# First rotary projections wait for their own weights alone, the key and query norms are inverted eight tiles at a time, and GpSimd clears the padded keys

### Which function is being tuned?

```
mod = (silu(c) @ wmod).reshape(4, 6, 1, 128)        # scale, shift, gate of the two parts
h = layernorm(x) * (1 + ca) + sa
x = x + ga * attn(h)                                # stage A
h = layernorm(x) * (1 + cb) + sb
x = x + gb * stack(h)                               # stage B, 6 layers

attn:  ct_q = x @ Wd_q + b;  query = ct_q @ Wu_q + b + rope(ct_q @ Wq_r + b)
       ct_kv = x @ Wd_kv + b; key = ct_kv @ Wu_k + b + rope(x @ Wk_r + b); value = ct_kv @ Wu_v + b
       softmax(query key^T / scale) value @ Wo + b
layer: q, k, v = split(shift_tokens(x) @ Wqkv)
       q, k = l2norm(q) * q_scale, l2norm(k) * k_scale
       q = q cos s + rotate_half(q) sin s;  k = k cos / s + rotate_half(k) sin / s
       sim = 8 q k^T in windows of 32 (own and the one before), masked;  x = softmax(sim) v @ Wo + x
       x = (a * gelu(gate)) @ W2 + b2 + x,  a, gate = layernorm(shift_tokens(x)) @ W1 + b1
```

### What does the change do?

1. "rope" on PE and DVE waits for nine loads in `s_a`. `selg` gets a semaphore of its own, for which only GpSimd's copy waits.
2. The norm steps are done for a pair, so for eight tiles at once. square_sums of both groups go into PSUM bank 2, those of the queries to the first two rows of each block of 32 and those of the keys, accumulated on top, to the next two. Copy, transposes, bound, Ln, Exp and Newton steps follow behind the key group alone, with 64 elements a partition in place of 32. The product with `rqs` now stands behind the keys' low part. norms, norm_rows and scale have one PSUM bank (3).
3. The eight pieces of `kz` are cleared by GpSimd, in one block in front of the last layer norm of stage A. ACT clears `pxT` later.

```diff
+    if engine == "gpsimd":
+        for m in range(HP):
+            put(0.02 * m - 0.1, "clear", m)
     if engine == "scalar":
-        for m in range(HP):
-            put(0.5 * m + 1.2, "clear", m)
+        put(6.0, "clear_probs")
...
-        for kind in ("square_sums", "norms", "norm_parts") + ("norm_rows",) * (g % 2):
+        for kind in ("square_sums",) + ("norms", "norm_parts", "norm_rows") * (g % 2):
...
-    bank_n = ring("n", (2, 3))
+    bank_n = ring("n", (3,))
     for step in plan["tensor"]:
...
-        if step[0] in ("square_sums", "norms", "norm_rows", "scale"):
+        if step[0] in ("norms", "norm_rows", "scale"):
             bank_n.fill(*step)
...
-                pe.wait_ge(s_a, 16 * 10)
+                pe.wait_ge(s_a, 16 * 9)
...
-                pe.wait_ge(*bank_n.free(*step))
+                pe.wait_ge(s_nsq, g // 2)
+
+                sums = pairsel[:, 0:SC] if g % 2 else pairsel[:, 2:2 + SC]
                 for j in range(GT):
-                    m = engine.matmul(bank_n.bank(*step)[SC * j:SC * (j + 1), :], pairsel[:, :], sq[:, (GT * g + j) % NSQ, :],
-                                      start=True, stop=True)
-                m.then_inc(bank_n.fills(*step), 1)
+                    m = engine.matmul(bank(2)[SC * j:SC * (j + 1), :], sums, sq[:, (GT * g + j) % NSQ, :], start=g % 2 == 0,
+                                      stop=g % 2 == 1, skip_group_check=True)
+                m.then_inc(s_squares, 1)
...
-        engine.dma_start(selg_raw, a["selg"].rearrange("p n w g m -> p (n w g m)")).then_inc(s_a, 16)
+        engine.dma_start(selg_raw, a["selg"].rearrange("p n w g m -> p (n w g m)")).then_inc(s_selg_raw, 16)
...
-                pool.wait_ge(s_parts, 2 * (n // TT) + 1)
+                pool.wait_ge(s_qnorm, n // TT + 1)
...
-                if g % 2:
-                    pool.wait_ge(s_fill_p, 5)
-                    engine.tensor_tensor(rn_t, rn_t, rn_y, ALU.mult).then_inc(s_newton, 1)
...
+                engine.tensor_tensor(t_k, t_k, y_k, ALU.mult).then_inc(s_newton, 1)
...
+                engine.tensor_copy(r_hi.bitcast(F32R), t_k).then_inc(s_newton, 1)
...
+                engine.tensor_tensor(r_lo, t_k, r_hi, ALU.subtract).then_inc(s_parts, 1)
+                pool.wait_ge(s_weigh, TT * (g // 2 - NRQ + 1))
+                engine.tensor_tensor(rqs[:, g // 2 % NRQ, :, :].rearrange("p t (k r) -> p t k r", r=2), t_q, y_q,
+                                     ALU.mult).then_inc(s_qnorm, 1)
```

More of the change, by code:

```diff
@@ L581, in newton @@
     def newton(g):
[L583 removed]
+        return g // 2 * 5
     def tensor(engine):
@@ L1173, in scalar @@
                     engine.copy(xs_hi[rows, f % NXS, WIN + late:], rT[rows, f % B, 0:T - late]).then_inc(s_xhi, 1)
-            elif kind == "clear":
-                m_, = k
+            elif kind == "clear_probs":
                 act.wait_ge(*late_a)
                 act.wait_ge(s_fill_p, 1)
[L1178 to L1182, removed]
+                cells = pxT[:, :, :, :, :, :].rearrange("p n s w k q -> p (n s w k q)")
+                engine.copy(cells, zeroc[:, :].broadcast_to([P, cells.shape[1]])).then_inc(s_pxT_clear, 1)
             elif kind == "heads":
@@ L1191, in scalar @@
                 g, = k
-                if g:
-                    act.wait_ge(*bank_n.full("norms", g - 1))
+                if g % 2 == 0:
+                    continue
+                if g > 1:
+                    act.wait_ge(*bank_n.full("norms", g - 2))
                 act.wait_ge(s_selr, 1)
-                act.wait_ge(*bank_n.full(*step))
-                engine.copy(nsq[:, :], bank_n.bank(*step)).then_inc(bank_n.empties(*step), 1)
+                act.wait_ge(s_squares, g + 1)
+                engine.copy(nsq[:, :], bank(2)).then_inc(s_nsq, 1)
             elif kind == "norms":
@@ L1363, in gpsimd @@
                 engine.memset(rn2[:, :, :], 0.0).then_inc(s_fill_p, 1)
+            elif kind == "clear":
+                m_, = k
+                pool.wait_ge(*late_a)
+                engine.memset(kz[:, m_, :, :], 0.0).then_inc(s_fill_d, 1)
             elif kind == "selr":
@@ L1430, in gpsimd @@
                 pool.wait_ge(s_newton, newton(g) + 3)
-                if g % 2:
-                    pool.wait_ge(s_fill_p, 5)
-                    engine.tensor_tensor(rn_t, rn_t, rn_y, ALU.mult).then_inc(s_newton, 1)
[L1434 to L1443, removed]
+                pool.wait_ge(s_fill_p, 5)
+                engine.tensor_tensor(t_k, t_k, y_k, ALU.mult).then_inc(s_newton, 1)
+                pool.wait_ge(s_newton, newton(g) + 4)
+                if g >= 2:
+                    pool.wait_ge(*bank_n.full("norm_rows", g - 2))
+                engine.tensor_copy(r_hi.bitcast(F32R), t_k).then_inc(s_newton, 1)
+                pool.wait_ge(s_newton, newton(g) + 5)
+                engine.tensor_tensor(r_lo, t_k, r_hi, ALU.subtract).then_inc(s_parts, 1)
+                pool.wait_ge(s_weigh, TT * (g // 2 - NRQ + 1))
+                engine.tensor_tensor(rqs[:, g // 2 % NRQ, :, :].rearrange("p t (k r) -> p t k r", r=2), t_q, y_q,
+                                     ALU.mult).then_inc(s_qnorm, 1)
             elif kind == "values":
@@ L1610, in constants @@
                                                two(np.cos(fr) * inv), two(np.sin(fr) * inv * s2)[over]], axis=1))
-    pairsel = np.zeros((P, SC), f)
-    pairsel[0:64, 0] = 1
-    pairsel[64:, 1] = 1
+    pairsel = np.zeros((P, SC + 2), f)
+    pairsel[0:64, 2] = 1
+    pairsel[64:, 3] = 1
     c["pairsel"] = pairsel
```

36 lines of the change are left out of this document (19 added, 17 removed).

### What did one profiled run look like?

The page is one execution under the profiler, slowest core; times in us unless marked ns, Lnnn a source line. Parts: engine busy times, 40 slices in busy tenths (PEclk is TensorE's granted clock), DMA queues, the critical chain, the costliest instruction groups (busy, mean ns, idle before and its releaser), DMA issues.

```text
span 1909.0 us, 49896 instructions
## 1 busy us (share of the span) xinstructions
PE 1786.2 (94%) x19311; PEld 1231.6 (65%) x19311; DVE 1623.7 (85%) x2743; ACT 1201.6 (63%) x2155; POOL 1296.1 (68%) x1684
## 2 busy tenths in 40 slices
PE   8999998799899999899999999999999999999997
PEld 3555454467667667676766676666666766777765
DVE  5887785799888988898898889987988899889983
ACT  2566667566566656666675666666756666667665
POOL 5212122787788777787787888778877777887762
PEclk8999999899999999999999999999999999999999
DMA  2000011455545554555545555554555455555553
GB/s 76 1 6 1 7 43 45 150 179 169 179 160 181 178 168 157 161 180 179 175 165 175 175 172 181 175 165 159 177 186 164 164 176 177 177 174 180 184 163 91
DMA packets 190743, 275.66 MB, mean 144 GB/s; under 512 B 23278, under 2 KB 87340, under 8 KB 190252
## 3 DMA queue, kind: packets, MB, share of 16 engines
q1 hardware_dynamic: 189004, 270.48, 43.3%
q10 hardware_dynamic: 1504, 2.00, 0.3%
HBM read 72.11 MB, written 52.43 MB: 65 GB/s over the span
## 4 chain that ended last, share of the span: by engine, by line
PE 33%; DVE 33%; POOL 13%; issue 11%; ACT 8%; DMA 1%; SPq 0%; ACTq 0%; POOLq 0%; DVEq 0%
DVE turned L977 12%; DVE kz L997 8%; PE psum L594 4%; POOL u L1418 3%; DVE rd L1013 3%; PE psum L832 3%; PE psum L665 3%; DVE smax L1004 3%; PE psum L791 3%; PE psum L688 3%; PE psum L679 3%; PE psum L802 2%; PE psum L596 2%; PE psum L595 2%; ACT L1071 2%
## 5 line engine op out<-in xcount | busy, mean ns | idle before, releaser
L977 DVE SCALAR_TENSOR_TENSOR turned<-psum,vecs,tabs 128x1024 f32<-128x1024 f32 x384 | 487.0, 1269 | 29.9 <-POOL u L1418 17.9
L1189 ACT ACTIVATE sq<-psum 128x512 f32<-128x512 f32 x384 | 227.6, 593 | 118.4 <-PE psum L596 117.2
L1407 POOL TENSOR_TENSOR sdiff<-sdiff,rqs 128x512 f32<-128x512 f32 x192 | 201.2, 1048 | 117.9 <-DVE sdiff L1009 117.2
L1418 POOL TENSOR_TENSOR qT<-turned,swapped 128x512 f32<-128x512 f32 x192 | 243.0, 1288 | 39.4 <-PE psum L770 39.4
L1418 POOL TENSOR_TENSOR u<-turned,swapped 128x512 f32<-128x512 f32 x192 | 241.9, 1282 | 39.8 <-DMA swapped<-turned 36.7
L997 DVE TENSOR_TENSOR kz<-u,psum 64x512 f32<-64x512 f32 x384 | 257.3, 670 | 7.7 <-PE psum L758 5.0
L791 PEld LDWEIGHTS psum<-pxT,v 128*64 128x64 f32 x6144 | 195.2, 138 | 75.7 <-issue 68.6
L1389 POOL TENSOR_TENSOR px<-px,rd 128x512 f32<-128x512 f32 x192 | 201.9, 1051 | 37.7 <-DVE rd L1015 35.6
L791 PE MATMUL psum<-pxT,v 128*64 128x64 f32 x6144 | 221.2, 225 | 5.1 <-DMA pxT<-scratch 2.2
L770 PE MATMUL psum<-kz,qT 128*32 128x128 f32 x6144 | 212.6, 276 | 6.0 <-DVE kz L997 5.8
L594 PE MATMUL psum<-xs_hi,wqk_hi 128*128 128x512 f32 x384 | 176.7, 460 | 40.7 <-DVE turned L977 40.6
(11 more groups left out here) (187 smaller groups left out, 3600.5 us busy)
## 6 DMA issues: line engine op xcount, KB each, us to landing
swapped<-turned SPq DMA_DIRECT2D x384, 256.0 KB, 2.9
scratch<-pt SPq DMA_DIRECT2D x192, 256.0 KB, 2.1
pxT<-scratch SPq DMA_DIRECT2D x384, 128.0 KB, 2.9
v<-v SPq DMA_DIRECT2D x192, 192.0 KB, 2.5
w_raw<-in_wqkv SPq DMA_DIRECT2D x36, 256.0 KB, 3.3
v<-v SPq DMA_DIRECT2D x144, 64.0 KB, 2.1
wo<-in_wo SPq DMA_DIRECT2D x12, 256.0 KB, 3.3
w_raw<-in_w SPq DMA_DIRECT2D x12, 170.5 KB, 2.5
```

The costliest lines, as they stand in the source:

```text
L977: engine.scalar_tensor_tensor(out=turned[:, n % NROT, :, :], in0=both, scalar=vec(("ks" if which else "qs", i)), in1=tabs[:, 2 * which:2 * ...
L1189: engine.activation(sq[:, n % NSQ, :], bank(n % 2), ACT.Square).then_inc(s_sq, 1)
L1407: engine.tensor_tensor(sdiff[:, :, :], sdiff[:, :, :], r_, ALU.mult).then_inc(s_weigh, 1)
L1418: engine.tensor_tensor(u[:, n % GT, :] if which else qT[:, m_, :], turned[:, n % NROT, 0, :], swapped[:, n % NSWAP, :], ALU.add).then_inc( ...
```

### How long did it take before?

| what | us |
|---|---|
| median of 3 runs (1908.01 to 1910.38) | 1909.49 |
| the profiled execution | 1910.79 |
| its span from first to last instruction | 1909.0 |
| PE busy / PE weight loads busy | 1786.2 / 1231.6 |
| DVE busy | 1623.7 |
| POOL busy | 1296.1 |
| ACT busy | 1201.6 |

### Did it help?

Faster: a run takes 0.69% less time than it did.

The changed kernel takes 1900.43 us (median of 8 runs, 1897.36 to 1905.11), the kernel before in the same sessions 1911.52 (1907.37 to 1917.98). The ratio is 0.9931, 95% interval [0.9913, 0.9949]: 0.7% faster. Forecast were 0.5% and about 1900 us, in a range that holds the time. The medians themselves differ by 11.1 us; the ratio's 0.7% is 13 us. The profiled execution after has a span of 1897.4 us, 11.6 less than the one of before.

A forecast was written before the change was run, and what follows sets the result against it. No engine bounds it: a chain of waits through PE, DVE, GpSimd and ACT, repeated 24 times, does. -1.65 - 2.2 - 13.8 + 9.8 - 1.7 = -9.5 us, from 1909.49 to about 1900; range 1895 to 1905.

The forecast's parts named there:

- Part 1 (-1.65 us): Start of stage A: first rotary product no longer waits for selg, starts near 13.4 us; bounds 1.0 and 1.8 gained.
- E (-13.8): FFN's GELU on ACT: query group's Ln and Exp vanish, third GELU sooner; -13.8 us, bounds -5 and -19.
- the 0.75 forecast: FFN's GELU stretch: third GELU starts 0.75 us sooner, in 17 of 25 passes.
- C (+9.8): GpSimd from px to u: wider Newton steps and earlier rqs delay turned 0.41 us, 24 times; bounds +5 and +17.
- the 0.6 that the forecast named as its sign: DVE's turned would wait 0.6 us for GpSimd's u in place of 0.24.
- B (-1.7): Longest DVE stretch of the cycle: query group's bound vanishes, 0.07 us in each of 24 cycles; bounds 0 and -3.6.
- The sentence on what GpSimd saves in the query group's place: GpSimd's time saved on the query group's steps lies at 1117 us, where it isn't awaited, so no gain counted.
- One bank (0): Scale waits about 0.2 us for kz at two tiles a cycle, counted 0, bounds 0 and +19; costly-bank rival, chance 0.12.
- Part 3 (-2.2): Border of the stages: moving ACT's clears gains 2.2 us, bounds -1 and -4.
- its three effects: At the border: DVE's wait for a square 1.25, Ln 0.35, rnT 0.7 us; together 2.3, less 0.15 for wider steps.

The follow-up runs named there:

- Part 1 alone: Kernel before with only the change that rope waits for nine loads and selg has its own semaphore: 0.9975 [0.9959, 0.9991].
- The two runs with more on ACT and on PE: Changed kernel plus, ahead of the GELU, two small ACT squares: 0.9913 against before; or the last gate piece's first PE product done three times: 0.9968.
- Part 3 alone: Kernel before with only the kz clears moved to GpSimd and ACT's clear of pxT later: 0.9979 [0.9963, 0.9995].

### Why was the prediction right, step by step?

**Part 1 (-1.65 us): the mechanism is right, the size too small, and its trace is noisy.** The product starts at 13.34 (forecast 13.4). The lead grows to 3.0 us by the first exponentials (53.19 before, 50.16 after). In this pair PE was granted a clock of 1.00 from 14 to 20 us where it had 0.67. That is not the rule: in the second trace of the changed kernel it was granted 0.53 there, without standing idle, and its first exponentials start at 52.66. Part 1 alone measured 0.25% less, 4.8 us, in an interval of 2 to 8. In the first pair of traces the fall of the clock at 146 us took the lead away again.

**Part 2, E (-13.8): right in mechanism, a little too large.** The table's wait is gone, PE's gate products set the GELU, and the third product of DVE comes 0.39 sooner behind the last gate, which with PE's 0.35 is the 0.75 forecast. The two runs with more on ACT and on PE show who holds it: 0.4 us on ACT cost nothing, 0.46 on PE cost all. The interval between two starts of `turned` that holds this stretch goes from 7.90 to 7.21 us, 0.69 less, in 16 of the 22 cycles; in the five that cross into the next layer it is next to nothing. Over all 22 it is 11.6 us in the first pair of traces and 10.8 in the second.

**Part 2, C (+9.8): right in size.** From `px` to the end of `u` GpSimd took 7.16 us and takes 7.54, 0.38 more (forecast 0.41). The rows of the groups after:

```profile
L1433 POOL TENSOR_TENSOR rq<-rq 128x64 f32<-128x64 f32 x48 | 15.4, 321 | 18.5 <-ACT rq L1205 18.4
...
L1448 POOL TENSOR_TENSOR rqs<-rq 128x32 f32<-128x32 f32 x48 | 12.8, 267 | 0.0
```

Two of the widened operations cost 66 and 68 ns more (321 and 322 for 255 and 254), the third 25, together 0.16 us, as forecast. DVE's idle time before `turned` rose only from 0.24 to 0.37, not to the 0.6 that the forecast named as its sign. But idle time is not the price. The `turned` ahead of this one started, before,

```profile
1102.47 1.24 DVE L977 SCALAR_TENSOR_TENSOR turned<-psum,vecs,tabs 128x1024 f32<-128x1024 f32 x1
```

so the next followed after 4.14 us; now it follows after 4.49 (1093.56 to 1098.05), 0.35 later. DVE too comes later, since it waits 0.34 in place of 0.20 us for PE at `rT`: PE's product there stands behind the transposes of `rn`, and `rn` comes 0.14 later from the widened Newton steps. With `rqs` as a later step:

```profile
1098.53 1.24 DVE L983 SCALAR_TENSOR_TENSOR turned<-psum,vecs,tabs 128x1024 f32<-128x1024 f32 x1
1102.81 1.28 DVE L983 SCALAR_TENSOR_TENSOR turned<-psum,vecs,tabs 128x1024 f32<-128x1024 f32 x1 [0.24 <-POOL u L1426]
```

which is 4.28 us: 0.21 of the 0.35 come from `rqs`, and 0.14 from the wider steps.

**Part 2, B (-1.7): too small.** The interval that holds the query group's bound goes from 3.70 to 3.59 us, 0.11 less, and a cycle has two such groups. That is 0.22 a cycle, 4.8 us in the 22; the forecast counted one bound and half of its length. The three terms together, -0.69 + 0.35 - 0.22 = -0.56, are what an undisturbed cycle gains, within 0.02 (63.26 to 62.72).

**Part 2, what the forecast left out: one cycle stood for all 24.** I took the cycle at 1062 to 1128 us for all of them, though the lengths of the others, 57.8 to 67.6, stood in the trace. The sentence on what GpSimd saves in the query group's place, that it lies where it isn't awaited, has held: the intervals where these steps stood on the chain did not change. What the forecast had no term for are cycles in which the swap lands late. The three from tile 72 on gained 2.2, 1.5 and 3.0 us in the first pair of traces. That is 5.2 us more than three undisturbed cycles gain, and close to the difference between the 5.7 us forecast for the cycles and the 11 to 12 measured. Other cycles went the other way, those from tile 152 and 344 by 1.1 and 1.4 us. In the first of them the chain runs through GpSimd's split of weights (`w_lo`) and on to its next `u`; that cause was read from the chain and not tried.

**One bank (0): right.** Scale waits 0.10 to 0.12 us at two tiles of most cycles (forecast 0.2). The rotation of banks for which the Trainium skill speaks ("Perfetto Trace Analysis", Optimizing Tensor Performance, Matmuls) is worth at most 4 us for a product whose reader is ahead anyway (1.0005, interval 0.9989 to 1.002), and 107 us for one whose bank is shared with a late reader: here the runs decide both ways.

**Part 3 (-2.2): right,** with 3.1 us at the border, inside its bounds of 1 to 4; 4.3 in the one trace of it alone. Of its three effects only `rnT`'s, 2.17 us sooner, was followed in the trace.

**Not in the forecast:** the last cycle and the tail are 2.4 to 3.5 us longer in the traces after. Most of that is PE's clock, as 30 us near the end show in before, after, and after's second trace (clock third from the end):

```profile
1876.00:1906.00 30.00, 23.82 (x204) 17.92 (x202) 10.69 (x28) 13.71 (x29) 5.30 (x11) 0.94 0.22 65
1865.00:1895.00 30.00, 21.78 (x161) 15.99 (x159) 9.03 (x24) 13.12 (x29) 5.15 (x11) 0.89 0.21 61
1870.00:1900.00 30.00, 22.04 (x156) 16.62 (x154) 9.03 (x24) 12.60 (x28) 4.23 (x10) 0.83 0.17 54
```

Of 30 us these granted clocks take 1.8, 3.3 and 5.1: 1.5 and 3.3 us more after than before. Part 3 alone has 103.99 us there too, so part 2 is not the only cause, and which pause begins it was not tried.

The sum was -9.5 us, the measured change -11 to -13. That they are so near is in part luck: part 1, the border, B and the late swaps gave more than forecast, E a little less, and the tail took 2.4 to 3.5 back. It is luck, too, that the time itself came out within 1 us of the forecast's 1900: the kernel before measured 1911.52 in the same sessions, 2.0 us above the 1909.49 from which the forecast started.

### What carries over to other kernels?

A cycle that repeats need not repeat in its waits: before one cycle is taken for all, list the lengths of all cycles, and where one is longer, find the interval in it that is. An operation that stands on the chain is not yet a cost: compare the same interval in a cycle where the chain goes another way. When a buffer ring is made smaller, look at the readers of everything that shares it: the price is set by the latest reader, not by the number of banks. To learn which of two engines holds a stretch, add a little work to each: what costs nothing is slack as far as the work added, what costs in full holds.

### What did the runs show that I had not expected?

PE's granted clock fell or did not fall behind the same pauses in executions of the same kernel: at 146 to 152 us behind pauses of 0.80 and 1.56 us, and near 225 and 288 us. The first of these falls lasts 6.8 us at half speed, the other two 3.4 each, which makes 6.8 us lost. One trace of before has none of the three, the other has all three, and its stage A is 7.1 us longer. For a change of a few us in such a stage, two traces are too few: take the stage's median of several runs, compare traces with the same falls, or read the lead ahead of the first pause.
